# A feed-forward, attention, feed-forward block: another order of work where the second feed-forward call begins

**Profiler page.** The page is one execution under the profiler, slowest core; times in us unless marked ns, Lnnn a source line. Parts: engine busy times, 40 slices in busy tenths (PEclk is TensorE's granted clock), DMA queues, the critical chain, the costliest instruction groups (busy, mean ns, idle before and its releaser), DMA issues.

```text
span 896.6 us, 13306 instructions
## 1 busy us (share of the span) xinstructions
PE 823.7 (92%) x4876; PEld 583.2 (65%) x4876; DVE 538.9 (60%) x871; ACT 444.9 (50%) x585; POOL 343.4 (38%) x392
## 2 busy tenths in 40 slices
PE   0799998999989999898899999998989999999998
PEld 0588777877868778533443444432768888888886
DVE  5778888887635787966888888881561111112232
ACT  6877777777515232324778887788221111111110
POOL 5787888879921175610434443222100000000000
PEclk9899999999999999976999999999999999999999
DMA  7334334334447121313101111000202222224555
GB/s 192 129 136 141 141 146 183 141 141 151 167 158 269 38 71 59 101 30 97 37 11 29 37 38 37 3 1 2 94 1 94 94 94 94 97 97 150 200 202 192
DMA packets 38538, 91.85 MB, mean 102 GB/s; under 512 B 12478, under 2 KB 21438, under 8 KB 31308
## 3 DMA queue, kind: packets, MB, share of 16 engines
q1 hardware_dynamic: 38460, 91.01, 29.9%
q10 hardware_dynamic: 16, 0.01, 0.0%
HBM read 62.29 MB, written 28.45 MB: 101 GB/s over the span
## 4 chain that ended last, share of the span: by engine, by line
PE 61%; DVE 17%; issue 7%; ACT 7%; POOL 6%; DMA 1%; SPq 0%; DVEq 0%; POOLq 0%; ACTq 0%
PE ps L1403 8%; PE ps L1404 7%; PE ps L1405 7%; DVE maxima L1234 6%; PE ps L1635 6%; PE ps L1558 5%; PE ps L1423 4%; PE ps L1425 4%; PE ps L1424 4%; PE ps L1617 3%; ACT lines L883 2%; DVE ps L1089 2%; DVE ps L1085 2%; POOL w_scaled L707 2%; ACT probs L1015 1%
## 5 line engine op out<-in xcount | busy, mean ns | idle before, releaser
L1234 DVE TENSOR_REDUCE maxima<-ps 128x1 f32<-128x512 f32 (+3 forms) x320 | 183.1, 629 | 33.4 <-PE ps L1564 24.3
L1015 ACT ACTIVATE probs<-ps,qk_unscale 128x1024 f32<-128x1024 f32 (+1 forms) x192 | 164.7, 897 | 68.3 <-PE ps L1617 66.7
L1403 PE MATMUL ps<-xT_hi,wT 128*128 128x512 f32 x448 | 180.1, 402 | 11.7 <-DVE wT L1097 5.9
L1404 PE MATMUL ps<-xT_hi,wT 128*128 128x512 f32 x448 | 177.1, 395 | 0.0
L1405 PE MATMUL ps<-xT_lo,wT 128*128 128x512 f32 x448 | 176.9, 395 | 0.0
L1105 DVE TENSOR_TENSOR hid<-silu_g,ps 128x512 f32<-128x512 f32 (+1 forms) x56 | 38.3, 684 | 137.9 <-PE ps L1405 137.2
L1558 PE MATMUL ps<-stack_k,stack_q 48*128 48x512 f16 (+3 forms) x384 | 105.9, 343 | 6.7 <-DVE maxima L1234 5.1
L837 POOL TENSOR_SCALAR_AFFINE_SELECT probs<-probs 128x256 f32<-128x256 f32 x128 | 52.2, 408 | 153.4 <-ACT probs L1015 153.3
L1403 PEld LDWEIGHTS ps<-xT_hi,wT 128*128 128x128 f32 x448 | 85.8, 191 | 32.3 <-DVE wT L1097 8.5
L897 ACT ACTIVATE silu_g<-ps 128x512 f32<-128x512 f32 x56 | 33.1, 592 | 136.3 <-PE ps L1405 136.2
L1405 PEld LDWEIGHTS ps<-xT_lo,wT 128*128 128x128 f32 x448 | 85.8, 191 | 18.5
(11 more groups left out here) (138 smaller groups left out, 1374.7 us busy)
## 6 DMA issues: line engine op xcount, KB each, us to landing
wT<-weights_split SPq DMA_DIRECT2D x35, 1024.0 KB, 4.8
weights_split<-wT SPq DMA_DIRECT2D x21, 1024.0 KB, 3.9
codes<-in_L_ffn_gate_q SPq DMA_DIRECT2D x14, 256.0 KB, 2.9
codes<-in_L_ffn_up_q SPq DMA_DIRECT2D x14, 256.0 KB, 3.4
codes<-in_L_ffn_down_q SPq DMA_DIRECT2D x14, 256.0 KB, 3.0
raw_w<-in_L_attn_qkv_w SPq DMA_DIRECT2D x4, 768.0 KB, 6.0
stack_q<-qk_rows SPq DMA_DIRECT2D x42, 64.0 KB
stack_k<-qk_rows SPq DMA_DIRECT2D x42, 64.0 KB
```

Source lines behind the costliest of these rows:

```text
L1015: act.activation(probs[step % 3][pair][:, :, c:HALF], ps[:, 2 * pair:2 * pair + 2, c:HALF], ACT.Exp, scale=qk_unscale[:, 1:2]).then_inc(ex ...
L1234: dve.tensor_reduce(maxima[:, c // BANK, st, heads[0]:heads[-1] + 1:2], ps[:, side_bank(item), 0:len(heads) * width].rearrange("p (j n) -> ...
L1403: pe.matmul(bank, w[0], xT_hi[:, kt, cols], start=kt == 0, stop=False)
L1404: pe.matmul(bank, w[1], xT_hi[:, kt, cols], start=False, stop=False)
```

**Old kernel.**

| what | value |
| --- | --- |
| median of 3 runs | 898.16 us (898.11 to 898.61) |
| the profiled execution's own time | 898.36 us |
| its span in the trace | 896.6 us |
| mean granted TensorE clock | 0.971 |
| PE (TensorE matmul) busy | 823.7 us, 92% of the span |
| DVE (VectorE) busy | 538.9 us, 60% |
| ACT (ScalarE) busy | 444.9 us, 50% |
| POOL (GpSimd) busy | 343.4 us, 38% |
| end of the last projected tile, start of the first gate matmul of the second call | about 656.9 us and 659.8 us |

**Reference program.**

```python
def _L0_ffn_ref(x, gate_q, gate_absmax, up_q, up_absmax, down_q, down_absmax):
    ...
    Wg = dequant_nf4(gate_q, gate_absmax, (M, HD))      # M, HD = 1792, 512
    Wu = dequant_nf4(up_q, up_absmax, (M, HD))
    Wd = dequant_nf4(down_q, down_absmax, (HD, M))
    g = jnp.einsum('bsh,mh->bsm', x, Wg)
    u = jnp.einsum('bsh,mh->bsm', x, Wu)
    h = jax.nn.silu(g) * u
    return jnp.einsum('bsm,hm->bsh', h, Wd)
x = L0_attn_hidden_states                               # 1 x 1024 x 512, float32
x = x + 0.5 * _L0_ffn_ref(_layernorm(x, axis=-1), ...)
x = x + _L0_attn_ref(_layernorm(x, axis=-1), ...)       # causal, 32 heads of 16, ends in ctx @ out_w + out_b
x = x + 0.5 * _L0_ffn_ref(_layernorm(x, axis=-1), ...)  # the same weights as above
```

**Modification.**

`SECOND_START` gives the order of the first four half units (unit, half) of the second call: (0, 0), (1, 0), (0, 1), (1, 1). `half_unit` gives the place of a half unit in the order, and slots and PSUM banks follow the place instead of the half. The turns of normalized tiles 0 to 3 move: 0 and 1 stand together after the projection of tile 5, 2 and 3 after that of tile 6, ahead of the projection of tile 7. Tiles 4 and 5 are turned after the first unit's gate and up, tiles 6 and 7 between gate and up of the second unit. The reload of unit 2 waits for the third half unit.

```diff
@@ -467,6 +467,14 @@
         FIRST_CONSTS, CONSTS = 3, 5
         SWAP = [p // D * D + (p + D // 2) % D for p in range(32)]
 
+        SECOND_START = [(0, 0), (1, 0), (0, 1), (1, 1)]
+
+        def half_unit(call, mt, half):
+
+            if (mt, half) in SECOND_START and call == 1:
+                return 2 * MT + SECOND_START.index((mt, half))
+            return 2 * MT * call + 2 * mt + half
+
         def wait_unit_free(eng, n):
 
 
@@ -475,7 +483,7 @@
             elif n < 2:
                 eng.wait_ge(down_used, 2 * DU)
             else:
-                eng.wait_ge(up_done, 2 * MT + 2 * n + 2)
+                eng.wait_ge(up_done, 2 * MT + 2 * n + (3 if n == 2 else 2))
 
         def wait_ring_free(eng, k):
 
@@ -890,11 +898,10 @@
                 act.activation(wT[k % RINGS][:, 0, :].rearrange("p (a n) -> p a n", a=2), ps[:, 4:6, :], ACT.Copy
                                ).then_inc(hi_ready, 1)
 
-            def silu(call, mt, half):
-                n = 2 * MT * call + 2 * mt + half
+            def silu(n, slot):
                 act.wait_ge(gate_done, n + 1)
                 act.wait_ge(hid_done, n + 1)
-                act.activation(silu_g[:, half, :], ps[:, 2 * half, :], ACT.Silu).then_inc(silu_done, 1)
+                act.activation(silu_g[:, slot, :], ps[:, 2 * slot, :], ACT.Silu).then_inc(silu_done, 1)
 
             def hs_hi(call, n, u, half, p):
                 if n >= MT + 2:
@@ -923,7 +930,7 @@
                 if kind == "hi":
                     split_hi(at_item[0])
                 if kind == "silu":
-                    silu(0, *at_item)
+                    silu(half_unit(0, *at_item), at_item[1])
                 if kind == "hhi":
                     j = at_item[0]
                     act.wait_ge(hid_done, 4 * (DOWN[0][j] + 1) + CREDIT)
@@ -1037,9 +1044,10 @@
 
             for st in range(EARLY_OUT, ST - 1):
                 context_hi(st, st % 2)
-            norm_hi(2 * ST, 0)
+            for st in range(2):
+                norm_hi(2 * ST + st, st)
             context_hi(ST - 1, 1)
-            for st in range(1, ST):
+            for st in range(2, ST):
                 norm_hi(2 * ST + st, st)
 
 
@@ -1047,14 +1055,17 @@
                 n = MT + DU * q + p
                 hs_hi(1, n, n % 2, 1 - q, p)
 
-            with act.Fori(0, MT - 1) as mt:
+            for mt, half in SECOND_START:
+                n = half_unit(1, mt, half)
+                silu(n, n % 2)
+            with act.Fori(2, MT - 1) as mt:
                 for half in range(2):
-                    silu(1, mt, half)
+                    silu(2 * MT + 2 * mt + half, half)
             act.wait_ge(hid_done, 2 * MT + 8 + CREDIT)
             hs_high(0, 0)
             hs_high(0, 1)
             for half in range(2):
-                silu(1, MT - 1, half)
+                silu(half_unit(1, MT - 1, half), half)
             act.wait_ge(hid_done, 4 * MT + CREDIT)
             for q in range(2):
                 for p in range(2 if q == 0 else 0, DU):
@@ -1098,12 +1109,11 @@
                                   w[:, 0, :].rearrange("p (a n) -> p a n", a=2).bitcast(F32), ALU.subtract
                                   ).then_inc(lo_ready, 1)
 
-            def hidden(call, mt, half):
-                n = 2 * MT * call + 2 * mt + half
+            def hidden(n, slot, mt, half):
                 dve.wait_ge(silu_done, n + 1)
                 dve.wait_ge(up_done, n + 5)
                 dve.tensor_tensor(hid[half][:, bass.ds(mt, 1), :].rearrange("p a n -> p (a n)"),
-                                  silu_g[:, half, :], ps[:, 2 * half + 1, :], ALU.mult).then_inc(hid_done, 1)
+                                  silu_g[:, slot, :], ps[:, 2 * slot + 1, :], ALU.mult).then_inc(hid_done, 1)
 
             def moments_attended(st):
 
@@ -1171,7 +1181,7 @@
                 if kind == "lo":
                     split_lo(at_item[0])
                 if kind == "hid":
-                    hidden(0, *at_item)
+                    hidden(half_unit(0, *at_item), at_item[1], *at_item)
             for p in range(DU):
                 v = UNITS + p
                 hs_lo(dve, DU + p + 1, v % 2, 1, DOWN[1][p], hs_ready)
@@ -1339,27 +1349,30 @@
                     dve.wait_ge(rstd_ready, 5)
                     normalize(0)
                     normalize(1)
-                if st > HT:
-                    norm_lo(2 * ST, st - HT - 1)
-                    normalize(st - HT + 1)
+                if st == HT + 1:
+                    for t in range(2):
+                        norm_lo(2 * ST, t)
+                        normalize(t + 2)
+                if st == HT + 2:
+                    for t in range(2, HT):
+                        norm_lo(2 * ST, t)
             add_attended(ST - 1)
-
-
-            norm_lo(2 * ST, 2)
-            norm_lo(2 * ST, 3)
             dve.wait_ge(rstd_ready, 6)
             norm_tiles(2 * ST, 1)
             def hs_low(q, p):
                 n = MT + DU * q + p
                 hs_lo(dve, DU * (2 + q) + p + 1, n % 2, 1 - q, p, hs_ready)
 
-            with dve.Fori(0, MT - 1) as mt:
+            for mt, half in SECOND_START:
+                n = half_unit(1, mt, half)
+                hidden(n, n % 2, mt, half)
+            with dve.Fori(2, MT - 1) as mt:
                 for half in range(2):
-                    hidden(1, mt, half)
+                    hidden(2 * MT + 2 * mt + half, half, mt, half)
             hs_low(0, 0)
             hs_low(0, 1)
             for half in range(2):
-                hidden(1, MT - 1, half)
+                hidden(half_unit(1, MT - 1, half), half, MT - 1, half)
             for p in range(2, DU):
                 hs_low(0, p)
             for p in range(DU):
@@ -1395,9 +1408,10 @@
                     pe.wait_ge(reloaded[u], 16 * k)
                 for half in halves:
                     cols = slice(half * HALF, (half + 1) * HALF)
-                    pe.wait_ge(hid_done, 2 * MT * call + 2 * mt + half + 1)
+                    n = half_unit(call, mt, half)
+                    pe.wait_ge(hid_done, n + 1)
                     for g in parts:
-                        bank = ps[:, 2 * half + g, :]
+                        bank = ps[:, 2 * (n % 2) + g, :]
                         for kt in range(KT):
                             w = [wT[u][:, part, (4 * g + kt) * P:(4 * g + kt + 1) * P] for part in range(2)]
                             pe.matmul(bank, w[0], xT_hi[:, kt, cols], start=kt == 0, stop=False)
@@ -1683,20 +1697,25 @@
                 if st + 1 < ST:
                     turn_ctx_tile(st + 1, (st + 1) % 2)
                 project_context(st, st % 2)
-                if st > HT:
-                    norm_turn(2 * ST + st - HT - 1)
-
-
-            norm_turn(2 * ST + HT - 1)
+                if HT < st < ST - 1:
+                    for t in (2 * (st - HT) - 2, 2 * (st - HT) - 1):
+                        norm_turn(2 * ST + t)
+
             pe.wait_ge(xT_ready, 2 * ST + HT)
+            pe.wait_ge(x_attended, ST - EARLY_OUT - 1)
+            gate_up(1, 0, 0, 1, halves=[0], parts=[0])
             pe.wait_ge(x_attended, ST - EARLY_OUT)
-            for g in range(2):
-                gate_up(1, 0, 0, 1, halves=[0], parts=[g])
-                for st in (HT + 2 * g, HT + 2 * g + 1):
-                    norm_turn(2 * ST + st)
+            gate_up(1, 0, 0, 1, halves=[0], parts=[1])
+            for st in (HT, HT + 1):
+                norm_turn(2 * ST + st)
+            gate_up(1, 1, 1, 1, halves=[0], parts=[0])
+            for st in (HT + 2, HT + 3):
+                norm_turn(2 * ST + st)
+            gate_up(1, 1, 1, 1, halves=[0], parts=[1])
             pe.wait_ge(xT_ready, 3 * ST)
-            gate_up(1, 0, 0, 1, halves=[1])
-            for mt in range(1, MT):
+            for mt in range(2):
+                gate_up(1, mt, mt, 1, halves=[1])
+            for mt in range(2, MT):
                 gate_up(1, mt, mt % 2, mt // 2 + 1)
             for q in range(2):
                 for p in range(DU):
```

**After the run.** New time over old: 0.9938, so faster.

| | before | changed |
| --- | --- | --- |
| median, first comparison | 898.38 us (6 runs, 897.13 to 899.57) | 892.18 us (6 runs, 891.31 to 893.93) |
| span of the traced execution | 896.6 us | 891.2 us |
| mean granted TensorE clock of it | 0.971 | 0.975 |
| PE busy, share of the span | 823.7 us, 92% | 821.2 us, 92% |
| TensorE's pauses between the last projections and unit 2 | 2.02 + 1.57 us | none |

The ratio is 0.9938, with a 95% interval of 0.9928 to 0.9948: 5.6 us less (4.7 to 6.5), and 6.2 us by the medians.

The account below looks back on a forecast made before the run. TensorE was taken to bound the stretch from the last projections into the second feed-forward call, standing still twice; 2.02 + 1.57 + 2 x 0.27 = 4.1 us off 898.16 gave 894.1 us, range 893.1 to 895.7.

Parts of the forecast that it names:

- 898.16 less 4.1: Whole kernel: the 4.1 us of removed pauses taken off 898.16 us, giving 894.1 us, range 893.1 to 895.7.
- The sum of the pauses, 4.1 us: Start of the second feed-forward call: 2.02 + 1.57 us of waits and 2 x 0.27 us for restarts gone.
- The timing: Second call's start: tiles 2 and 3 split near 657.4 us, 4 and 5 ready at 663.2, 6 and 7 split by 669.3.
- The tighter reload: Unit 2's weights: issued about 676.0, wanted 681.4, median slack 0.6 us; at 7.1 us landing, a 1.7 us wait.
- The rival that taking the pauses out would bring a slice of low clock into the second call: Second feed-forward call: one slice at 0.6 costs some 9 us, about 903 us; slower by over 0.2% had chance 0.04.

**Why the mechanism was right and the time still lay outside the range.**

The main cause of the gain is that TensorE no longer stands still where the second feed-forward call begins. It had waited 2.02 us for the low halves of normalized tiles 2 and 3 and 1.57 us for those of tiles 6 and 7; after the change it waits for neither. From start to start of its matmuls these pauses had delayed it by 2.27 and 1.82 us, together 4.1 us. From the matmul with which the output projections start again after attention to the last down matmul, the kernel before took 255.1 us in its trace, and the changed one 250.9, 251.1 and 251.0 us in three traces: 4.0 to 4.2 us.

- **The step that failed: "898.16 less 4.1", with a range from 893.1 to 895.7.** It booked the stretch ahead of the changed place at no difference at all. It had no term for what the granted clock does in the first feed-forward call; the clock stood in the prediction only as a risk for the second. Measured were 892.18 us against 898.38 us for the kernel before in the same comparison, 6.2 us less (ratio 0.9938, 0.9928 to 0.9948). Timed twice more, the same change gave medians 4.1 us apart (893.57 against 897.66, ratio 0.9970, 0.9952 to 0.9989) and 4.9 us apart (892.37 against 897.25, ratio 0.9947, 0.9935 to 0.9958). The first comparison's 2.1 us beyond the pauses divide into three equal parts: the kernel before came out 0.7 us above the median of all its 52 runs (897.71 us), the changed one 0.7 us below that of its 24 (892.87 us), and 0.7 us is left between 4.8 and 4.1 us. The first two parts are luck of the draw.
- **Where the missing term arises.** In the first call TensorE pauses four times for 2.1 to 2.7 us in all eight traces of this kernel and its variants, and behind such a pause the granted clock fell from 1.00 to 0.50 for about 3 us in some executions and not in others, in 24 of 32 cases. The fall near 258 us cost about 1.5 us. With 20.5 us at a clock of 0.50 the first attention projection started at 306.4 to 307.0 us, with 13.7 us at 304.7 to 305.8, with 10.2 us at 304.0. The traced execution of the kernel before had 20.5 us and reached this point at 307.0 us, the first of the changed kernel 13.7 us and 305.8 us; that is the 1.2 us by which their traces differ beyond the 4.2. The timed runs sort in the same way by their mean clock: the kernel before has a median of 898.19 us at 0.971, 896.96 us at 0.975 and 892.94 us at 0.979. At an equal clock the changed kernel was 3.5 to 4.4 us shorter.
- **The sum of the pauses, 4.1 us: right, with one term misread.** For each restart it booked 0.50 - 0.23 = 0.27 us, the length of a restart's first matmul less the usual distance from one matmul's start to the next. Those are two different quantities; any matmul in full flow is shown 0.39 us long. What the rows show is 0.25 us for each pause, the part of it that the idle time leaves out, and that this comes so near is luck. The timing held within 0.3 us. Tiles 2 and 3 were split half a microsecond before the gate began (forecast 0.4), tiles 4 and 5 were normalized 0.07 us before TensorE turned them (0.1), and tiles 6 and 7 were split over 1 us before they were wanted (1.2). The last tile's moments came 0.9 us later after the projections' start than before, where 1.1 was forecast. The reciprocal deviations came as far behind them as before (normalizing started 2.73 us after the last moments, 2.72 us before).
- **Both parts of the change are needed, and the prediction told them apart too little.** It booked one pause to the moved turns and one to the second unit's half. With the order of half units changed alone, the stretch fell by 1.7 us, to 253.4 us. With the turns moved alone it stayed at 255.3 us: the 2.0 us pause reappeared as 2.1 us in front of the turns of tiles 4 and 5, since the chain from the last projected tile through statistics, deviation and normalization sets that point. The matmuls of another half unit, put ahead of the next point where the chain is wanted, cover it.
- **The tighter reload, said to have 0.6 us of slack and to be the risk: right, a little tighter than said.** The reload waited for one half unit more and TensorE never waited for it; the same edit made alone gave a ratio of 1.0005 (0.9987 to 1.0023). It was issued 5.25 us before its unit was wanted and landed after 4.7 to 4.8 us, which leaves 0.4 to 0.5 us. Put off by one more half unit, it made TensorE wait 4.96 us.
- **The rival that taking the pauses out would bring a slice of low clock into the second call, about 903 us: did not occur.** The granted clock was 1.00 from 630 us on in both kernels. Part 1 of "TensorE: Matmul & The Clock Gate" in the Trainium skill says that activity releases the throttle and idleness brings it back, so taking pauses out should not lower the clock. The traces agree: from 636 us on the clock stood at 1.00 through pauses of 2.02 and 1.57 us and without them, and with a pause of 4.96 us made there it fell to 0.50; in the first call it fell only behind pauses.

What stays open: five traces of kernels with the new order of half units restarted their projections at 634.2 to 636.4 us, three traces of kernels without it at 637.0 to 637.5 us. Ahead of 307 us the clock stood at 0.50 for 20.5 us in each of the three and for 10.2 to 13.7 us in the five. An effect of the changed program on the first 307 us, where both do the same work, is thus not excluded, and comparing at an equal clock would hide it. The timed runs speak against one of 1 to 2 us: the order of half units alone gave medians 1.7 us apart, just what its stretch gives, and the mean clock was 0.975 or more in 23 of 46 runs of the kernel before and in 15 of 24 of the changed one. Nor is it excluded that the removed pause of 2.02 us made the clock fall in some runs that were not traced; it did in none of the four traces that have a pause of 2.0 or 2.1 us there. Either could be the 0.7 us that are left, and so could chance. No run isolates them.

**What to carry to other kernels.**

A pause that ends on a chain through several engines is not removed by moving the work in front of it: here it moved to the next place where the chain is needed, and went only when independent matmuls stood there to cover it. So count for each pause how much such work is at hand, and try the parts of a change together. For a gain of half a per cent, read it from marks inside the trace, compare timed runs at an equal mean clock as well as over all, and time the change more than once. Three runs that agreed within 0.5 us (898.11 to 898.61) came from a kernel whose 52 runs spread over 7 us. And look at the pauses that the change leaves alone: a fall of the clock behind one of them moved the time by 1.5 us, a third of what the change was worth.

**What the runs showed of the hardware.**

- Whether the clock falls behind a pause of 2.1 to 2.7 us differs from run to run of one program. Behind the pause of 2.1 us near 43 us it fell in seven of eight traces, behind those of 2.4 to 2.7 us near 112 us in four, near 153 us in eight, near 258 us in five, each time to a granted clock of 0.50; near 258 us that cost about 1.5 us. Behind the pauses of 2.0 to 2.1 us at the start of the second call it fell in none of four traces, behind one of 4.96 us in the one trace that has it, at a cost of 1.5 us.
- At the granted clock of 0.50, the 1.2 GHz level, a matmul of 512 columns came every 0.43 us, against 0.23 us at 2.4 GHz. The Trainium skill has these two levels in "TensorE: Matmul & The Clock Gate", Part 1, and the trace agrees.
- The 52 runs of the kernel before took 892.80 to 899.91 us, the shortest at mean clocks of 0.983 and 0.979, the longest at 0.971. The traces, at 0.971 to 0.977, show the falls of the clock behind 3 us of such differences; none of the shortest runs was traced.
- A reload of 1 MB landed 4.8 us (median) after its issue, in the traces with and without the change (4.6 or 4.7 us at best). A schedule that issues it 5.25 us ahead held in every trace of it, by 0.4 to 0.5 us in the one measured.
